# Tiles 0 to 3 in an order of their own on all five engines, in a fused attention and layer-norm kernel

**Profiler page.** One profiled execution on the slowest core, in us unless ns is written; L12 is line 12 of the kernel. 1 busy time (PEld: TensorE's weight loads), 2 busy tenths in 40 slices (PEclk: granted clock), 3 DMA queues, 4 the chain that ended last, 5 costly groups with the idle time before them and its releaser, 6 DMA issues.

```text
span 1722.2 us, 55455 instructions
## 1 busy us (share of the span) xinstructions
PE 1657.0 (96%) x22544; PEld 1321.8 (77%) x22544; DVE 1308.3 (76%) x2450; ACT 862.7 (50%) x1742; POOL 1279.8 (74%) x1292
## 2 busy tenths in 40 slices
PE   6799999999999999999999999999999999999992
PEld 4677877878887878878778877887778877878771
DVE  7477777777778778778778778778778778778774
ACT  4245445445445445455455555555455555455543
POOL 4367787787777778778778778778778778778756
PEclk9899999999999999999999999999999999999996
DMA  6666666666666666666666666666666666666541
GB/s 235 141 165 173 179 173 170 168 186 173 180 174 170 186 172 170 186 168 178 180 171 179 179 168 176 180 168 179 175 170 174 183 167 174 181 170 175 158 124 56
DMA packets 388918, 294.25 MB, mean 171 GB/s; under 512 B 296883, under 2 KB 296883, under 8 KB 388662
## 3 DMA queue, kind: packets, MB, share of 16 engines
q1 hardware_dynamic: 345654, 223.55, 49.0%
q10 hardware_dynamic: 43008, 67.15, 13.0%
HBM read 156.24 MB, written 67.24 MB: 130 GB/s over the span
## 4 chain that ended last, share of the span: by engine, by line
PE 88%; DVE 3%; issue 3%; ACT 2%; POOL 2%; ACTq 1%; DMA 0%; SPq 0%; POOLq 0%; DVEq 0%
PE ps_k L700 21%; PE ps_q L700 19%; PE ps_y L768 19%; PE ps_v L700 19%; PE ps_s L734 5%; PE ps_o L753 5%; ACTq L670 1%; DMA x_t<-in_xt 0%; POOL probs L339 0%; ACT v_tok L606 0%; POOL z L359 0%; ACT z L564 0%; DVE z L549 0%; DVE stA L486 0%; ACT x L564 0%
## 5 line engine op out<-in xcount | busy, mean ns | idle before, releaser
L359 POOL TENSOR_TENSOR z<-z,b_row 128x512 f32<-128x512 f32 x128 | 193.8, 1533 | 234.7 <-DVE z L549 234.7
L599 ACT ACTIVATE q_sb<-ps_q,mr 128x512 f32<-128x512 f32 x127 | 87.5, 689 | 551.7 <-issue 549.0
L431 DVE STREAM_TRANSPOSE qT<-q_sb 128x512 f32<-128x512 f32 x128 | 137.4, 1074 | 110.8 <-ACT q_sb L599 110.7
L299 POOL TENSOR_TENSOR x_t<-x_t,mr_row 128x512 f32<-128x512 f32 x126 | 196.0, 1556 | 3.6 <-ACT mr_row L625 3.6
L374 POOL TENSOR_TENSOR o_sb<-o_sb,x 128x512 f32<-128x512 f32 x128 | 162.2, 1287 | 36.1 <-ACT o_sb L564 36.1
L339 POOL TENSOR_TENSOR probs<-probs,inv 128x512 f32<-128x512 f32 x128 | 136.1, 1063 | 60.2 <-DVE inv L498 60.2
L549 DVE TENSOR_TENSOR z<-z,g_row 128x512 f32<-128x512 f32 x128 | 88.7, 693 | 117.2 <-ACT z L564 116.3
L305 POOL TENSOR_TENSOR xT_lo<-x_t,xT_hi 128x512 fp32r<-128x512 f32 x127 | 165.4, 1302 | 13.3 <-ACT xT_hi L579 13.3
L368 POOL TENSOR_TENSOR x<-x,res 128x512 f32<-128x512 f32 x128 | 163.0, 1295 | 0.5 <-ACT x L564 0.5
L700 PE MATMUL ps_k<-wk_hi,xT_hi 128*128 128x512 f32 x508 | 154.3, 425 | 4.6 <-ACT wk_hi L593 4.4
L768 PE MATMUL ps_y<-wo_hi,oT_hi 128*128 128x512 f32 x512 | 141.3, 398 | 9.8 <-DVE oT_lo L515 9.8
(11 more groups left out here) (113 smaller groups left out, 3662.1 us busy)
## 6 DMA issues: line engine op xcount, KB each, us to landing
x_t<-in_xt SPq DMA_DIRECT2D x64, 512.0 KB, 4.6
k_bd<-kT SPq DMA_DIRECT2D x512, 64.0 KB, 2.5
v_d<-v_tok ACTq DMA_DIRECT2D x128, 256.0 KB, 2.2
v_key<-v_d SPq DMA_DIRECT2D x128, 256.0 KB, 3.8
p_bd<-pT ACTq DMA_DIRECT2D x512, 64.0 KB, 2.4
res<-in_xr SPq DMA_DIRECT2D x64, 512.0 KB, 5.3
out<-o_sb SPq DMA_DIRECT2D x64, 512.0 KB, 2.9
x_in<-in_xa SPq DMA_DIRECT2D x63, 512.0 KB, 5.6
```

The source lines that it names most:

```text
L299: nc.gpsimd.tensor_tensor(x_t[v % 2][:, j, :, :], x_t[v % 2][:, j, :, :], mr_row[v % 2][:, :, 0, j].unsqueeze(1).to_broadcast([P, EC, P]), ...
L359: nc.gpsimd.tensor_tensor(z[:, j, :], z[:, j, :], b_row[:, :], ALU.add).then_inc(z_done, 1)
L431: nc.vector.transpose(qT[t % 2][:, :, :].rearrange("p n h -> p h n"), q_sb[:, :].rearrange("p (h d) -> p h d", d=D)).then_inc(qT_done, 1)
L599: nc.scalar.activation(q_sb[:, :], q_bank.get(t, ps_q[:, :]), ACT.Copy, scale=mr[t // 2 % 3][:, 3, t % 2:t % 2 + 1]).then_inc(q_put, 1)
```

**Old kernel.**

| what | value |
|---|---|
| time, median of 3 runs | 1721.25 us (1720.46 to 1721.42) |
| time of the profiled execution | 1723.94 us, span 1722.2 us |
| TensorE busy | 1657.0 us (96%) |
| VectorE busy | 1308.3 us (76%) |
| GpSimd busy | 1279.8 us (74%) |
| ScalarE busy | 862.7 us (50%) |
| TensorE busy in the first of 40 slices of the span | 6 tenths, then 7, then 9 |
| mean granted TensorE clock from 40 to 50 us, and from 60 to 70 us | 0.83, 0.66 |
| the same from 80 to 140 us | 1.00 |
| TensorE busy from 80 to 90 us | 10.00 us |

**Task.**

```python
def _L0_attn_ref(x, Wq, bq, Wk, bk, Wv, bv, Wo, bo):
    N, S, E, H = (4, 2048, 512, 16)
    n, s, e = x.shape                      # (8, 2048, 512)
    h, d = (H, D)
    scale = 1.0 / math.sqrt(d)
    def proj(W, b):
        y = jnp.einsum('nse,fe->nsf', x, W) + b
        return y.reshape(n, s, h, d).transpose(0, 2, 1, 3)
    ...
    scores = jnp.einsum('nqhd,nkhd->nhqk', Q, K) * scale
    attn = jax.nn.softmax(scores, axis=-1)
    out = jnp.einsum('nhql,nlhd->nqhd', attn, V)
...
x = x + _layernorm(_L0_attn_ref(_layernorm(x), ...))
x = x + _layernorm(_L0_ffn_ref(_layernorm(x), ...))
```

**Patch.** Slots 1 to 3 of the loop are written out by hand on each engine, and the loop begins at s = 4. The operations of the loop become functions and are otherwise the same; no operation is added, removed or resized. New functions of the SyncE queue:

```diff
+            def keys_out(t):
+                sp.wait_ge(kT_done, t + 1)
+                if t >= 2:
+                    sp.wait_ge(s_ready, t - 1)
+                else:
+                    sp.wait_ge(k_zeroed, 1)
+                for g in range(4):
+                    rows = slice(32 * g, 32 * g + 32)
+                    sp.dma_start(k_bd[rows, t % 2, g % 2, :], kT[t % 2][rows, :, :].rearrange("p n h -> p (n h)")
+                                 ).then_inc(k_moved[t % 2], DMA)
+
+            def values_back(t):
+                sp.wait_ge(v_stored[t % 2], DMA * (t // 2 + 1))
+                if t >= 2:
+                    sp.wait_ge(o_ready, t - 1)
+                sp.dma_start(v_key[t % 2][:, :, :],
+                             v_d[t % 2].rearrange("(r w) (h d) -> (w h) r d", w=8, d=D)).then_inc(v_moved[t % 2], DMA)
+
+            def next_x(v):
+                sp.wait_ge(stats_done["X"], 2 * (v - 1))
+                load_x(v)
+
+            def next_xt(v):
+                if v == 2:
+                    sp.wait_ge(first_low, 1)
+                sp.wait_ge(xlo_done, 2 * v - 3)
+                load_xt(v)
+
```

```diff
# SyncE
+            keys_out(0)
+            keys_out(1)
+            values_back(0)
+            next_xt(2)
+            keys_out(2)
+            values_back(1)
+            sp.dma_start(bo_row[:, :], bo.rearrange("(a f) -> a f", a=1).broadcast_to([P, E])).then_inc(b_loaded, DMA)
+            next_x(3)
+            rows_of(2)
+            sp.dma_start(g_row[:, :], ln_g.rearrange("(a f) -> a f", a=1).broadcast_to([P, E])).then_inc(b_loaded, DMA)
+            sp.dma_start(b_row[:, :], ln_b.rearrange("(a f) -> a f", a=1).broadcast_to([P, E])).then_inc(b_loaded, DMA)
+            keys_out(3)
+            values_back(2)
+            sp.wait_ge(w_split, 4)
+            load_r(0)
+            load_r(1)
+            next_x(4)
+            next_xt(3)
+            rows_of(3)
+
+            for s in range(4, NT + 8):
...
# GpSimd
+            x_low(2)
+            normalise(0)
+            normalise(1)
+            x_low(3)
+            x_root(2)
+            normalise(2)
+            x_centre(4)
+            x_low(4)
+            x_root(3)
+            x_centre(5)
+
+            for s in range(4, NT + 8):
...
# VectorE
+            less_top(0)
+            weigh(0)
+            low("o", 0, wo_hi, wo_lo)
+            p_turn(0)
+            k_turn(2)
+            less_top(1)
+            low("o", 1, wo_hi, wo_lo)
+            weigh(1)
+            q_turn(2)
+            p_turn(1)
+            x_moments(2)
+            o_low(0)
+            less_top(2)
+            weigh(2)
+            k_turn(3)
+            p_turn(2)
+            q_turn(3)
+            o_low(1)
+            x_moments(3)
+            y_in(0)
+            y_stats(0)
+
+            for s in range(4, NT + 8):
...
# ScalarE
             x_high(2)
+            exponent(0)
             v_in(1)
-
-            for s in slots:
-                t = s + 1
-                if 3 <= t < NT:
-                    x_high(t)
-                t = s - 2
-                if tile(t):
-                    act.wait_ge(o_ready, t + 1)
-                    nc.scalar.activation(oT_hi[t % 2][:, :, :].rearrange("p a (r n) -> p r a n", r=2),
-                                         ps_o[:, :, 0:E // 2].rearrange("p r (a n) -> p r a n", a=EC), ACT.Copy
-                                         ).then_inc(ohi_done, 1)
-                t = s - 1
-                if tile(t):
-                    act.wait_ge(sub_done, t + 1)
-                    nc.scalar.activation(probs[t % 2][:, :, :, :], probs[t % 2][:, :, :, :], ACT.Exp, scale=SCALE
-                                         ).then_inc(exp_done, 1)
+            cast("o", 0, wo_hi)
+            probs_out(0)
+            exponent(1)
+            cast("o", 1, wo_hi)
+            q_in(2)
+            x_high(3)
+            v_in(2)
+            o_high(0)
+            probs_out(1)
+            exponent(2)
+            q_in(3)
+            o_high(1)
+            probs_out(2)
+            v_in(3)
+            x_high(4)
+
+            for s in range(4, NT + 8):
+                if tile(s + 1):
+                    x_high(s + 1)
+                if tile(s - 2):
+                    o_high(s - 2)
+                if tile(s - 1):
+                    exponent(s - 1)
                 v = (s - 4) // 2
...
# TensorE
-            for s in range(2, NT + 2):
-                if s == 2:
-                    keys(2)
+            keys(2)
+            scores(1)
+            queries(2)
+            values(2)
+            mixed(0)
+            scores(2)
+            keys(3)
+            queries(3)
+            mixed(1)
+            output(0)
+            values(3)
+            output(1)
+            for s in range(4, NT + 2):
                 if s - 1 < NT:
                     scores(s - 1)
-                if s == 2:
-                    queries(2)
-                if s == 3:
-                    keys(3)
                 mixed(s - 2)
                 if s < NT:
-                    if s > 3:
-                        keys(s)
-                    if s > 2:
-                        queries(s)
+                    keys(s)
+                    queries(s)
                     values(s)
                 output(s - 2)
 
```

More of the change, by code:

```diff
@@ L164, in fused @@
         k_bank, q_bank, v_bank = {1: ps_o[:, 0, :]}, {1: ps_o[:, 1, :]}, {1: ps_y[:, :]}
-        slots = range(1, NT + 8)
         def tile(t):
@@ L203, in rows_of, with store @@
                              ).then_inc(mr_loaded[v % 2], DMA)
+            def keys_out(t):
[22 more added lines that the diff above has]
+                load_xt(v)
+            def store(v):
+                sp.wait_ge(out_done, 2 * (v + 1))
+                sp.dma_start(out[v], o_sb[:, v % 2, :, :]).then_inc(stored[v % 2], DMA)
             for j in range(2):
@@ L223, in _ @@
             load_half("o", wo, 1)
-            for s in range(NT + 8):
-                t = s - 1
-                if tile(t):
[L228 to L232, removed]
-                if s == 2:
[L234 to L239, removed]
+            keys_out(0)
[19 more added lines that the diff above has]
+                if tile(s - 1):
+                    values_back(s - 1)
                 if s % 2 == 0:
@@ L246, in _ @@
                     if v < NV:
-                        sp.wait_ge(stats_done["X"], 2 * (v - 1))
-                        load_x(v)
+                        next_x(v)
                 else:
@@ L251, in _ @@
                     if pair(v):
-                        sp.wait_ge(out_done, 2 * (v + 1))
-                        sp.dma_start(out[v], o_sb[:, v % 2, :, :]).then_inc(stored[v % 2], DMA)
+                        store(v)
                     v = (s + 3) // 2
                     if v < NV:
[L256 to L260, removed]
-                if tile(t):
[L262 to L270, removed]
+                        next_xt(v)
+                if tile(s):
+                    keys_out(s)
                 v = (s + 3) // 2
@@ L306, in x_low, with normalise @@
                                         xT_hi[t % 2][:, :, :].bitcast(F32), ALU.subtract).then_inc(xlo_done, 1)
+            def normalise(t):
+                pool.wait_ge(inv_done, t + 1)
+                nc.gpsimd.tensor_tensor(probs[t % 2][:, :, :, :].rearrange("p i u k -> p (i u) k"),
+                                        probs[t % 2][:, :, :, :].rearrange("p i u k -> p (i u) k"),
+                                        inv[t % 2][:, :, :].rearrange("p i u -> p (i u)").unsqueeze(2).to_broadcast([P, 32, H]),
+                                        ALU.mult).then_inc(norm_done, 1)
             nc.gpsimd.memset(minus_half[:, :], -0.5).then_inc(consts, 1)
@@ L332, in _ @@
                     root("A", v)
-                t = s + 1
[L334 to L342, removed]
+                if s % 2 == 1 and tile(s + 1):
+                    x_low(s + 1)
+                if tile(s - 1):
+                    normalise(s - 1)
                 v = (s + 3) // 2
@@ L345, in _ @@
                     x_root(v)
[L346 to L351, removed]
+                if s % 2 == 0 and tile(s + 1):
+                    x_low(s + 1)
+                if tile(s + 2):
+                    x_centre(s + 2)
                 v = (s - 5) // 2
@@ L432, in q_turn, with y_in @@
                                     q_sb[:, :].rearrange("p (h d) -> p h d", d=D)).then_inc(qT_done, 1)
+            def y_in(t):
+                v = t // 2
+                dve.wait_ge(y_ready, t + 1)
+                if t == 0:
+                    dve.wait_ge(b_loaded, 3 * DMA)
+                if v >= 3:
+                    dve.wait_ge(out_done, 2 * (v - 3) + t % 2 + 1)
+                nc.vector.tensor_tensor(x1[:, v % 3, t % 2, :], ps_y[:, :], bo_row[:, :], ALU.add).then_inc(y_done, 1)
@@ new lines, in y_stats, with less_top @@
+            def y_stats(t):
+                v = t // 2
+                dve.wait_ge(y_done, t + 1)
```

(106 more changed lines are left out.)

**Effect.** Change in run time: -0.32%.

The changed kernel took 1715.75 us, the median of 9 runs (1711.08 to 1717.53), against 1721.25 us for the kernel before on the same chip (median of 9, 1719.82 to 1723.35). The ratio is 0.9968 with a 95% interval of 0.9958 to 0.9978: 5.5 us, or 0.32%, faster. The forecast was 13 us, 1705 to 1714 us. The direction was right, the size was not.

The account below looks back on a forecast made before the run. TensorE was taken as the bound, with only its idle time in tiles 1 to 3 to win: 16.0 - 1.9 - 0.5 - 0.5 - 0.4 = 12.7, rounded up to 13 us, giving 1708.3 us, range 1705 to 1714.

Parts of the forecast that it names:

- the late keys bounded tiles 1 and 2: TensorE's waits at scores(1), 4.66 us, and scores(2), 6.51 us, end with the copied keys landing; sending keys earlier removes them.
- The two new waits before keys(3): VectorE's transpose of queries(2) ahead of scores(2), about 1.9 us; GpSimd's xT_lo(3) behind normalising tile 1, about 0.5 us.
- The gaps are too short, I think, to lower the clock: TensorE's remaining waits in the early tiles would not lower its granted clock, so no loss was counted for them.
- Lateness of tile 3's softmax: ScalarE starts tile 3's exponential some 2.7 us later against keys(4), against slack of about 2.3: estimated 0.5 us lost.

**Why the prediction was wrong in size.**

The main cause of the gain is that TensorE no longer waits for late copies of the keys in tiles 1 and 2 (4.66 and 6.51 us before), and that the softmax, the queries and the loads were put in an order in which little else takes their place. From the start of keys(2) to that of keys(4) the kernel before takes 44.55 us, the changed one 32.27. The keys of tile 1 leave the queue at 33.30 us instead of 36.68. Those of tile 2 are turned by VectorE at 41.90 us instead of 52.62, and their copies land in 2.1 to 2.4 us instead of 7.8 to 9.2: six loads had been issued in the 8 us ahead of them before, and one, 4.8 us ahead, in the changed kernel. With the DMA queue's order alone the kernel took 1726.68 us, with the computing engines' orders alone 1732.91 us, against 1718.22 us before on that chip. Neither half makes the kernel faster by itself. In the first two profiles 5.4 of the 12.3 us were then offset elsewhere.

The forecast of 13 us missed by stretches as follows, by these two profiles (spans 1722.2 and 1715.3 us, 6.9 apart):

| stretch | forecast gain | gain in the profiles |
|---|---|---|
| start to keys(2) | 0 | -1.35 |
| keys(2) to keys(4) | 13.5 | 12.28 |
| keys(4) to keys(6) | -0.5 | -2.87 |
| keys(6) to the end | 0 | -1.16 |
| sum | 13 | 6.9 |

- That the late keys bounded tiles 1 and 2, and that sending them ahead would remove both waits: right. scores(1) no longer waits, nor does output(0).
- The two new waits before keys(3), forecast at 1.9 us for queries and 0.5 us for xT_lo(3): right, 2.28 and 0.55 us.
- "The gaps are too short, I think, to lower the clock": wrong. The granted clock averaged 0.66 from 50 to 55 us after the gaps of 2.28 and 0.55 us, and keys(3) took 4.61 us instead of 3.00, 1.6 us lost. When the same program ran again, 2.23 and 0.51 us of waiting were followed by a clock of 0.50, and keys(3) with queries(3) took 8.5 us instead of 5.8. Of five profiles with these two waits, two lost 1.6 us, two 2.8 us, and one, in a kernel that differed only from 58 us on, nothing: twelve matmuls at 1.20, 1.09 and 1.09 us per four. The Trainium skill, "TensorE: Matmul & The Clock Gate", Part 1, calls the number of matmuls that run at the low clock after a kernel's start "run-variable". The five profiles show the same of the slow matmuls after these waits.
- Lateness of tile 3's softmax costs 0.5 us at tile 4: mis-sized. The step counted the engines and left out the queue. scores(4) waited 2.41 us: 0.8 for the queries, turned at 81.49 us where 80.65 was due, and 1.6 for the keys of tile 4. These left at 76.86 us, behind the round trip of statistics over DRAM and behind a load of 512 KB whose issue took 2.84 us, and the last of them landed at 83.0. With GpSimd's centring of tile 5 moved into its idle time the keys were turned 4.2 us after the start of keys(4) instead of 7.0, yet left at 76.74 us, and the wait was 3.17 us. With the key copies put ahead of the load as well it was nil, and the kernel took 1710.19 us against 1712.57 us for the change alone and 1719.35 us before on that chip. Run again, the changed kernel waited 0.77 us here, so this loss varies. The Trainium skill, "DMA: Bandwidth & Descriptors", under "Issuing engines are not separate DMA queues", says that copies from all issuing engines interleave on the same 16 DMA engines. The trace agrees in this: from 75 to 81 us these were busy for 0.95 of the time, and the key copies, sent by the SyncE queue, took 4.2 to 4.3 us to land, while the copies of the probabilities, sent beside them by the ScalarE queue, took 4.2 to 4.5.
- The start was counted as unchanged. keys(2) began at 35.43 us before and 36.78 us after, and nearly all of the difference (1.31 us) is there when the first projection starts, at 12.40 and 13.71 us, after its wait for the weights and before the two orders differ. Chance alone is not shown for it: the two profiles with the queue's old order began keys(2) at 35.43 and 35.65 us, the six with the new one at 36.03 to 36.78. What makes the difference stays open.
- Nothing was allowed for what varies between executions of equal code, past keys(6) above all. The profile before, on which the sum was built, had a span of 1722.2 us, some 3 us above that kernel's usual one (median time 1721.25 us, less about 1.7 between time and span). Two things bear on where these 3 us lay, and they point different ways. Past 110 us, leaving out two waits at the end that every profile has, TensorE stood still for 4.7 us in that profile, for 4.2 us in the changed kernel's first one, and for 1.1 to 2.3 us in the six others; this would put the 3 us behind the waits that were summed. But up to keys(6) the two profiles of the changed kernel are 8.1 and 9.4 us ahead of it, and the medians only 5.5 and 6.8 us apart, which would fit waits that are mostly shorter than in that one profile. It stays open, since there is one profile of the kernel before.

The 5.5 us of the first comparison and the 6.8 us of the second (1719.35 to 1712.57) agree within their intervals. So 6 to 7.5 us of the forecast are missing. Up to keys(6) the profiles account for 4.9 and 3.6 us of them: 1.2 and 2.4 us between keys(2) and keys(4), which the clock's 1.6 and 2.8 us cover, 2.4 and 0.5 us at tile 4, and 1.35 and 0.7 us at the start. The rest is not assigned. The part of tile 4 is the one that a better order removes.

**What to carry to other kernels.**

A reordered prologue must be judged on the queue that issues its DMAs as on an engine: a wait or a long issue there holds back every copy behind it, and an engine made faster just in front of it gains nothing until the copy is moved too. When several engines' orders are changed together, they may be worth something only together, so one half tried alone says little of the whole. And before waits of one profile are summed into a forecast of under one per cent, compare its span with the kernel's median, look in a second profile whether the waits are the same, and leave room for the clock after each wait that remains.

**What the runs showed of the hardware that was not expected.**

- The issue of one DMA on the SyncE queue mostly took 0.3 to 0.6 us, but 2.84 us for x_in(5). It did not hang on the load: with the key copies issued in its place, the first of them took 2.87 us. The 16 DMA engines were busy for 0.85 and 0.95 of these stretches.
- Four key copies of 64 KB each landed in 7.8 to 9.2 us in the kernel before, where three loads of 512 KB and three of 256 KB had been issued in the 8 us before them, in 4.2 to 4.3 us behind one load of 512 KB, and in 2.0 us with that load behind them.
- The store of 2 KB of statistics took from 68.02 to 73.05 us until the queue went on to read it back, where in the changed kernel it took from 70.16 to 73.08 us.
- The same idle of TensorE, 2.2 to 2.4 us and 0.5 us within 4 us, was followed by no loss of clock in one execution, by 1.6 us of loss in two and by 2.8 us in two.
